# Softmax reciprocals spread over the partitions by two DMAs through device memory

### What is the reference?

```python
scores = einsum('bhgqd,bhkd->bhgqk', qg, k) * scale
probs  = softmax(scores.astype(float32), axis=-1)
out    = einsum('bhgqk,bhkd->bhgqd', probs, v)      # then out @ Wo
x      = x + tanh(g_xattn[i]) * out
```

### What does the change do?

The four turns on TensorE and the copy on ScalarE are gone. SyncE writes the 128 x 4 reciprocals of a group into a row of 512 in device memory (four rows in turn), and a second transfer reads the row back onto all partitions of an SBUF tile (two in turn), which VectorE's output multiply then waits for. `pe_values` waits for the output multiply of the group before in place of the copy. SyncE's order becomes: the 16 transfers of group `q`, the spread of `q - 1`, the row of `q`.

```diff
@@ Core.__init__
+        self.recip_rows = nc.dram_tensor("recip_rows", (4, GROUP * P), F32, kind="Internal").ap()
@@ pe_values
             self.wait(pe, self.p_turned[q % 3], 256 * (q // 3 + 1))
-            self.wait(pe, self.recip_saved, q + 1)
+            self.wait(pe, self.o_made, q)
@@
-    def pe_recip(self, pe, q):
-
-        self.wait(pe, self.recip_done, q + 1)
-        self.wait(pe, self.o_made, q)
-        for h in range(GROUP):
-            i = (4 * q + h) % self.UNITS
-            last = pe.transpose(self.c.bank(4, P, self.HD, at=h * P),
-                                self.recip[:, i:i + 1].to_broadcast([P, self.HD]), self.c.ident[:])
-        last.then_inc(self.recip_made, 1)
@@ tensor
-            for q in self.quad_at(s, self.PV - 1):
-                self.pe_recip(pe, q)
@@
-    def act_recip(self, act, q):
-
-        self.wait(act, self.recip_made, q + 1)
-        act.activation(self.recip_sb[0:self.HD, :], self.c.bank(4, BANK, self.HD), ACT.Copy)\
-           .then_inc(self.recip_saved, 1)
@@ scalar
-            for q in self.quad_at(s, self.PV - 1):
-                self.act_recip(act, q)
@@ dve_output
-        scale, out = (v[0:self.HD, :].rearrange("p (h i b) -> p h i b", i=4, h=GROUP) for v in (self.recip_sb, self.o_sb))
+        scale, out = (v[0:self.HD, :].rearrange("p (h i b) -> p h i b", i=4, h=GROUP) for v in (self.spread[q % 2], self.o_sb))
         self.wait(dve, self.pv_done, q + 1)
+        self.wait(dve, self.recip_spread[q % 2], 16 * (q // 2 + 1))
@@
+    def sp_recip_row(self, sp, q):
+
+        cols = slice(4 * q % self.UNITS, 4 * q % self.UNITS + 4)
+        self.wait(sp, self.recip_done, q + 1)
+        self.wait(sp, self.o_made, q - 3)
+        sp.dma_start(self.c.recip_rows[q % 4].rearrange("(h n) -> n h", h=GROUP), self.recip[:, cols],
+                     allow_slow_non_contiguous=True).then_inc(self.recip_row, 16)
+
+    def sp_recip_spread(self, sp, q):
+
+        self.wait(sp, self.recip_row, 16 * (q + 1))
+        self.wait(sp, self.o_made, q - 1)
+        sp.dma_start(self.spread[q % 2][0:self.HD, :], self.c.recip_rows[q % 4].partition_broadcast(self.HD))\
+          .then_inc(self.recip_spread[q % 2], 16)
@@ sync
-        for q in range(self.Q):
-            self.sp_quad(sp, q)
+        for q in range(self.Q + 1):
+            if q < self.Q:
+                self.sp_quad(sp, q)
+            if q:
+                self.sp_recip_spread(sp, q - 1)
+            if q < self.Q:
+                self.sp_recip_row(sp, q)
```

More of the change, by code:

```diff
@@ L375, in __init__ @@
             "scored": U, "max_done": U * (norm or rope), "bias_done": U, "exp_done": U, "recip_done": Q,
-            "recip_made": Q, "recip_saved": Q, "p_hi": U, "p_lo": U, "p_blocks": U,
+            "recip_row": 16 * Q, "recip_spread0": 8 * Q, "recip_spread1": 8 * Q, "p_hi": U, "p_lo": U, "p_blocks": U,
             "p_turned0": 256 * len(range(0, Q, 3)), "p_turned1": 256 * len(range(1, Q, 3)),
@@ L395, in __init__ @@
             s["scored"], s["max_done"], s["bias_done"], s["exp_done"])
-        self.recip_done, self.recip_made, self.recip_saved = s["recip_done"], s["recip_made"], s["recip_saved"]
+        self.recip_done, self.recip_row = s["recip_done"], s["recip_row"]
+        self.recip_spread = [s["recip_spread0"], s["recip_spread1"]]
         self.p_hi, self.p_lo, self.p_blocks = s["p_hi"], s["p_lo"], s["p_blocks"]
@@ L1069, in run @@
             self.oT = [pair(f"oT{i}", [P, GROUP * P]) for i in range(2)]
-            self.recip_sb, self.o_sb = c.xn[:, 2, :], c.xn[:, 3, :]
+            self.spread, self.o_sb = [c.xn[:, 2, :], sb("recip_spread", [P, GROUP * P])], c.xn[:, 3, :]
             self.top, self.bias, self.sums, self.recip = (
```

### What does the profiler show before the change?

One profiled execution on the slowest core, in us unless ns is written; L12 is line 12 of the kernel. 1 busy time (PEld: TensorE's weight loads), 2 busy tenths in 40 slices (PEclk: granted clock), 3 DMA queues, 4 the chain that ended last, 5 costly groups with the idle time before them and its releaser, 6 DMA issues. The chain is left out here.

```text
span 1764.4 us, 27805 instructions
## 1 busy us (share of the span) xinstructions
PE 1577.8 (89%) x9749; PEld 965.2 (55%) x9880; DVE 1102.9 (63%) x2061; ACT 1038.9 (59%) x1874; POOL 1103.4 (63%) x782
## 2 busy tenths in 40 slices
PE   2788999999999999689889999999976899999668
PEld 0366666666666654344555555555533877764323
DVE  7446666666666675582577777777744575657463
ACT  1338877777778775331365666666641486768241
POOL 6527868677686776443577877678643376657261
PEclk9898999999999999899999999999998999999879
DMA  3214555464554546500245543444441166547500
GB/s 119 113 61 104 129 106 141 89 152 127 106 140 90 115 109 130 185 22 13 95 115 134 136 130 79 133 132 96 102 90 60 46 145 143 115 84 148 170 41 24
DMA packets 245611, 188.32 MB, mean 107 GB/s; under 512 B 23729, under 2 KB 237105, under 8 KB 238305
## 3 DMA queue, kind: packets, MB, share of 16 engines
q1 hardware_dynamic: 241104, 148.27, 36.1%
q10 hardware_dynamic: 4368, 38.28, 5.9%
HBM read 76.35 MB, written 1.05 MB: 44 GB/s over the span
## 5 line engine op out<-in xcount | busy, mean ns | idle before, releaser
L926 POOL TENSOR_TENSOR l1x_probs<-l1x_exp,l1x_probs 128x768 bf16<-128x768 f32 x128 | 233.0, 1829 | 89.2 <-ACT l1x_probs L685 89.1
L926 POOL TENSOR_TENSOR l2x_probs<-l2x_exp,l2x_probs 128x512 bf16<-128x512 f32 x128 | 163.6, 1282 | 68.9 <-ACT l2x_probs L685 68.7
L677 ACT ACTIVATE l1x_exp<-psum,l1x_exp_bias,l1x_q_scale 128x768 f32<-128x768 f32 x128 | 126.6, 989 | 112.9 <-DVE l1x_exp_bias L856 112.5
L31 PE MATMUL psum<-round_weights_hi,context_T_hi 128*128 128x256 bf16 (+1 forms) x640 | 173.9, 272 | 9.7 <-PEq L1467 6.1
L677 ACT ACTIVATE l2x_exp<-l2x_exp,l2x_exp_bias 128x512 f32<-128x512 f32 x128 | 92.3, 721 | 150.4 <-DVE l2x_exp_bias L850 149.7
L854 DVE TENSOR_REDUCE l1x_score_max<-psum 128x1 f32<-128x768 f32 x128 | 121.9, 953 | 92.2 <-PE psum L33 92.1
L33 PE MATMUL psum<-round_weights_hi,context_T_lo 128*128 128x256 bf16 (+1 forms) x640 | 173.8, 272 | 0.0
L32 PE MATMUL psum<-round_weights_lo,context_T_hi 128*128 128x256 bf16 (+1 forms) x640 | 173.8, 272 | 0.0
L936 POOL TENSOR_TENSOR round_weights_lo<-round_weights,round_weights_hi 128x1024 bf16<-128x1024 f32 (+1 forms) x60 | 124.3, 2075 | 66.0 <-ACT round_weights_hi L710 65.9
L926 POOL TENSOR_TENSOR l3x_probs<-l3x_exp,l3x_probs 128x768 bf16<-128x768 f32 x64 | 116.4, 1823 | 48.5 <-ACT l3x_probs L685 48.4
L873 DVE STREAM_TRANSPOSE l1x_prob_blocks<-l1x_probs 128x768 f32<-128x768 f32 x128 | 124.2, 970 | 28.6 <-POOL l1x_probs L926 28.4
(11 more groups left out here) (379 smaller groups left out, 4747.9 us busy)
## 6 DMA issues: line engine op xcount, KB each, us to landing
l1x_pT<-l1x_prob_blocks SPq DMA_DIRECT2D x512, 96.0 KB, 2.3
l2x_pT<-l2x_prob_blocks SPq DMA_DIRECT2D x512, 64.0 KB, 2.0
l3x_pT<-l3x_prob_blocks SPq DMA_DIRECT2D x256, 96.0 KB, 2.3
round_weights<-l_qkv_dram ACTq DMA_DIRECT2D x12, 1536.0 KB, 6.0
l1x_wo_raw<-l_wo_dram ACTq DMA_DIRECT2D x7, 1024.0 KB, 8.2
l2x_wo_raw<-l_wo_dram ACTq DMA_DIRECT2D x7, 1024.0 KB, 8.3
round_weights<-l_qkv_dram SPq DMA_DIRECT2D x4, 1536.0 KB, 10.4
l3f_w_raw<-l_w_dram SPq DMA_DIRECT2D x6, 1024.0 KB, 12.8
```

The source lines that it names most:

```text
L31: pe.matmul(out, lh, rh, start=first, stop=False)
L677: act.activation(E[:], E[:] if self.rope else c.ps[:, lo:hi], ACT.Exp, bias=self.bias[:, i:i + 1], scale=scale, accum_out=self.sums[:, i:i ...
L926: pool.tensor_tensor(low, self.E[u % 3][:], high, ALU.subtract).then_inc(self.p_lo, 1)
```

### What were the times without the change?

| | |
|---|---|
| median of 3 runs | 1770.67 us (1770.29 to 1772.57) |
| profiled execution, its own time | 1766.18 us |
| its span in the profile | 1764.4 us |
| TensorE (PE) busy | 1577.8 us, 89% |
| VectorE (DVE) / ScalarE (ACT) / GpSimd (POOL) busy | 63% / 59% / 63% |
| mean granted TensorE clock | 0.964 of full speed |

### Did it help?

Run time went up by 4.4%.

| | before | after |
|---|---|---|
| median | 1771.62 us (4 runs, 1770.29 to 1773.29) | 1849.99 us (4 runs, 1845.05 to 1855.61) |
| profiled execution, its own time / span | 1766.18 / 1764.4 us | 1845.05 / 1843.3 us |
| TensorE busy | 1577.8 us | 1575.2 us |
| mean granted TensorE clock | 0.964 | 0.937 |
| share of 16 DMA engines, queue q1 | 36.1% | 44.7% |

The change made the kernel slower: ratio 1.0445, 95% interval 1.0411 to 1.0479. From its first output multiply to its last, the first attention takes 525 us (was 521), the second 471 (was 415), the third 222 (was 212). The stage windows of the changed kernel answer to the earlier trace rows and have the same columns; they are a little wider than those.

What follows compares the result with a forecast made beforehand. TensorE was taken to set the pace in the three attention stages. From 1770.7 us, 34 for the turns and 5 for their wait came off and 5 for stage ends went on: 1737 us, likeliest 1725 to 1768.

Steps and rivals of the forecast that it cites:

- Removing the turns: TensorE, all three attentions: four fp32 turns gone for each of 80 groups, 0.43 us a group, saving 34 us.
- The 5 us counted beside that: TensorE: the turns' wait for the output multiply of the group before, now needed one step later, saving 5 us.
- 9.6 + 0.6 + 2.0 = 12.2 us just fits in 12.8: Second attention, SyncE's queue: sixteen issues, spread's issue and landing fit the four steps before the output multiply.
- The stage ends: Ends of the three attentions: row, landing, spread, landing exposed, 2 us each, adding 5 to 6 us in all.
- VectorE has slack: VectorE, at or below about three quarters busy: a small lateness of the spread stalls it, but its slack covers that.
- The rival that was named: Second and third attention: row holds SyncE's queue 5 us, not 0.6; 106 us replace 21 saved, about 1855; slower given 0.12.

### Why was the prediction wrong?

The prediction was 1737 us, and the kernel took 1850: the sign was wrong.

**Main cause.** VectorE waits for the spread in front of its output multiply, 136 us in sum. The row of a group stands in SyncE's queue behind the group's own sixteen transfers, and the spread behind the next group's sixteen. With a constant in place of the reciprocals, so without that wait, the kernel took 1780.6 us; with the row moved ahead of its own sixteen transfers and the spread right behind them, bytes and waits kept, 1793.8. A second cause works through the first: the row goes as 512 pieces of 4 bytes, and the transfers issued behind it are held up. With 128 pieces of 16 bytes, at the old place in the queue, the kernel took 1793.7 us. With the order and the pieces both altered it took 1758.2, 0.5% below the kernel before (ratio 0.9948).

**What held.** Removing the turns does shorten the stream of TensorE by about what its starts showed, 0.43 us a group, and not by the 0.60 listed: the changed kernel's first attention, whose steady groups do not wait, gained 10.1 us up to its 26th group, 0.39 a group. The 5 us counted beside that, for a wait of the turns, do not show: with order and pieces both altered a steady group gains 0.41 to 0.44 us, the turns alone.

**The step that failed: "9.6 + 0.6 + 2.0 = 12.2 us just fits in 12.8".** The prediction added up the path from the last block of probabilities to the landing of the spread: sixteen issues, the spread's issue, its landing. It held that against the mean period of a group in the second attention. Each term but the spread's issue was too small, and the limit was an average.
- The sixteen issues were priced by their median duration, 16 x 0.60. From the first start to the last end they take 10.2 us undisturbed, as there is a gap of 0.04 us between two, and 10.2 to 12.2 before the change in the second attention, where some single issues took up to 1.85 us. After it they took 10.2 to 14.8, with single issues of up to 3.0 us; with 16-byte pieces it was 12.1 at the most.
- The spread lands in 3.7 us in the middle, not in the 2.0 of its neighbours, and took up to 13.3 behind two weight loads. With the later weight loads cut to 16 elements a partition the kernel took 1812.2 us: they add to the loss, and do not make it.
- The period of 12.8 us is a mean over groups that stand 13 to 15.7 us apart in the steady part and 8 to 12 at the end, where sixteen issues alone need over 10.

So 10.2 to 14.8 us of issues and 3.4 to the landing, which is counted from the spread's issue, give 14 to 18 us for a path that had to fit in some 14, and in less at the end. With the multiply one step later in the second attention, and nothing else changed, the kernel took 1810.9 us.

**The stage ends** were priced at 5 to 6 us in all, 2 us for each landing of a row or a spread. They cost 14, 18 and 13 us. The last row took over 7 us to land (SyncE waited 7.0, 7.6 and 7.5 us for it); with 128 pieces of 16 bytes the wait was 2.3 to 2.7.

**"VectorE has slack" was the wrong comfort.** It is busy 60% of the span, but its instructions run in order: while it waits for the spread it takes no row maxima, and TensorE may run only a few units ahead. While VectorE waited 11.3 us for one spread, TensorE was busy 4.79 of 9 us, and over the next 7 us its granted clock was 0.54. Over the second attention it was 0.92, and TensorE was busy longer with less work.

**The rival that was named**, a row that holds the queue for 5 us in every group, gave 1855 us; that this is close to what came is luck. The row's issue takes 0.39 us, and SyncE waited for a row's landing only six times, 26.5 us in all. The row's harm falls on the packets of the transfers behind it. The Trainium skill ("DMA: Bandwidth & Descriptors", section Specifications) says that below 512 B the DMA engine reads, modifies and writes. No run here shows that mechanism; 4 and 16 bytes both lie below that size, and the traces have 1768 slow packets with the one against none with the other.

**Left open.** With row and spread moved early and the row in 16-byte pieces the time is 1758.2 and not 1737. About 26 us are gained in the steady groups of the three attentions (11.1 + 10.6 + 4.0) where 0.43 us for each of 80 groups, 34 us, were counted; the last groups of the attentions gain nothing and give back 14 us. SyncE's queue, which has no pause at the end of the second attention and needs 11.9 us a group there where it was 10.6, is a likely part of that; no run shows it. Nor was it tried whether the number of the row's pieces or their size does the harm.

### What carries over to other kernels?

Before a value is moved from an engine to a transfer in a busy queue, add up the queue's order from first issue to landing, in the shortest period of the loop and not in the mean one, and ask which in-order engine will stand still if it comes late. Put a transfer that someone waits for ahead of bulk that nobody waits for yet (1849.99 against 1793.78 us here). Look at the size of the pieces, not only the bytes: 2 KB in 512 pieces of 4 bytes did more harm to its neighbours than the same 2 KB in 128 pieces of 16 (1849.99 against 1793.67 us).

### What did the runs show of the hardware?

- A transfer can be short to issue and slow those behind it. The write of 512 pieces of 4 bytes to device memory issues in 0.39 us; 512-byte packets behind it then took up to 4.6 us, where 0.16 us was the most before. With 128 pieces of 16 bytes none took over 0.3. At the end of a stage SyncE waited over 7 us for the one to land and 2.3 to 2.7 for the other.
- In the changed kernel a read of one 2 KB row to 128 partitions landed in 3.2 us at the least, where an SBUF to SBUF transfer of 64 KB landed in 2.0.
- An issue on SyncE's queue can take longer when the queue is loaded: 0.60 us in the middle for a transfer of the second attention, 1.85 at the most before the change and 3.03 after it.
- VectorE's multiply of 128 x 512 fp32 took 0.65 us with contiguous runs of 32 in its SBUF operand and 1.05 us with that operand read in steps of four elements.
